# Gated feed-forward on one core: down products five tiles behind, an earlier turn of two tiles, another order of the first loads and of the warm-up

## The edit

- The down product in a slot is that of five tiles back (`before(i - 1, j)`), in every body from the third on. The last slot of the second body runs one down product, not two. The last slot of the last body, which had none, runs one.
- VectorE's result of a tile follows its down product, one slot later than before; the factor for the tile's next use (`row_results`) is computed right after it.
- SyncE stores the finished rows one slot later.
- In the last body VectorE turns tiles 28 and 29 between the two halves of h of the next tile, not behind them.
- The load of cond and the norm weights is first on ScalarE's queue; the first part of x moves from there to the head of SyncE's.
- Warm-up: three matmuls of 512 columns and two of 128 ahead of the cond products (four and five before), one of 512 behind each of the two cond products, and two of 128 behind both (three before).

```diff
--- before.py
+++ after.py
@@ -32,7 +32,7 @@
 
 FP16_BIAS = 1536.0
 ROUND_FP16 = ROUND + 0x6600
-WARM_LONG, WARM_SHORT, WARM_BETWEEN = 4, 5, 3
+WARM_LONG, WARM_SHORT, WARM_LAST = 3, 2, 2
 RSQRT_SEED = float(0x5F3759DF)
 RSQRT_STEPS = 3
 
@@ -285,14 +285,16 @@
                                                                                       r=QUADS, g=QUADS))\
                         .then_inc(turned[j], 16)
 
-            def body(i, first, load, last):
+            def body(i, first, load, last, late_row=True):
                 for j in range(TILES):
                     by_tensor = last and j >= TILES - 2
                     if not by_tensor:
                         store_blocks(i, j, not first)
 
-                    if j % per_batch == 1 and not first:
-                        store_row((i - 1) * ROWS + j // per_batch)
+                    if j == 0 and late_row:
+                        store_row((i - 1) * ROWS - 1)
+                    if j == per_batch and not first:
+                        store_row((i - 1) * ROWS)
                     if load and j == 1:
                         load_rows(i + 2)
                         load_columns(i + 2)
@@ -300,8 +302,8 @@
                         gather_blocks(i * TILES + j, j, not first)
 
 
-            sp.dma_start(cond_norm_sb[:, :], cond_norm_t).then_inc(cond_loaded, 16)
-            sp.dma_start(xt_sb[:, 0, 1, 0:TOK], x_cols[0, :, 1, 0:TOK]).then_inc(xt_first_loaded[1], 16)
+            for k in range(K):
+                sp.dma_start(xt_sb[:, 0, k, 0:TOK], x_cols[0, :, k, 0:TOK]).then_inc(xt_first_loaded[k], 16)
             sp.dma_start(up_sb[:, 0, 1, :], up_t[:, 0, 1, :]).then_inc(up_first_loaded[1], 16)
             sp.dma_start(xt_sb[:, 0, :, TOK:body_tokens], x_cols[0, :, :, TOK:body_tokens]).then_inc(xt_loaded, 16)
             sp.dma_start(up_sb[:, 1, :, :], up_t[:, 1, :, :]).then_inc(up_loaded[0], 16)
@@ -311,12 +313,14 @@
             load_rows(1)
             sp.dma_start(down_sb[:, :, :], down_t).then_inc(down_loaded, 16)
             load_columns(1)
-            body(0, True, True, False)
-            with sp.Fori(1, bodies - 2) as i:
+            body(0, True, True, False, False)
+            body(1, False, True, False, False)
+            with sp.Fori(2, bodies - 2) as i:
                 body(i, False, True, False)
             body(bodies - 2, False, False, False)
             body(bodies - 1, False, False, True)
 
+            store_row(batches - ROWS - 1)
             store_row(batches - ROWS)
             for j in range(per_batch):
                 sp.wait_ge(y_done, (batches - 1) * per_batch + j + 1)
@@ -487,15 +491,15 @@
                     gate_half(i, j, 1)
 
                     if last and j == TILES - 1:
+                        down_product(*before(i - 1, j), True)
                         near_transposes()
                     elif second and j >= 1:
                         if j == 1:
                             pe.wait_ge(down_q_ready, 1)
                             pe.wait_ge(h_ready, HALVES * TILES)
-                        for n in range(j - 1, j if j < TILES - 1 else TILES):
-                            down_product(i - 1, n, n >= 2)
+                        down_product(i - 1, j - 1, j == TILES - 1)
                     elif not second:
-                        down_product(i - 1, j, True)
+                        down_product(*before(i - 1, j), True)
                     if last and j == TILES - 1:
                         last_val_half()
                     else:
@@ -509,7 +513,8 @@
             for k in range(K):
                 nc.tensor.matmul(scale_ps[k][:, 0:batches], norm_sb[:, k, :], cond_sb, start=True, stop=True)\
                     .then_inc(scale_ps_ready, 1)
-            warm_up(WARM_BETWEEN, P)
+                warm_up(1, BLOCK)
+            warm_up(WARM_LAST, P)
             first_body()
             body(1, False, True)
             with pe.Fori(2, last_body) as i:
@@ -643,7 +648,7 @@
                     if j == 2 and not last:
                         next_squares(i)
 
-            act.dma_start(xt_sb[:, 0, 0, 0:TOK], x_cols[0, :, 0, 0:TOK]).then_inc(xt_first_loaded[0], 16)
+            act.dma_start(cond_norm_sb[:, :], cond_norm_t).then_inc(cond_loaded, 16)
             act.dma_start(up_sb[:, 0, 0, :], up_t[:, 0, 0, :]).then_inc(up_first_loaded[0], 16)
             act.wait_ge(bias_ready, 1)
             nc.scalar.activation(gelu[:, 0, 0:1], round_bias[:, :], ACT.Gelu)
@@ -869,18 +874,20 @@
                 result(0, 2)
                 dve.wait_ge(y_done, 3)
                 row_results(2, 2)
-                result(0, 3)
 
             def body(i, last):
                 for j in range(TILES):
+                    early_turn = last and j in (1, 2)
                     h_half(i, j, 0)
-                    row_results((j - 1) % TILES, (j - 1) % TILES)
                     if j == 0:
                         scaled_parts(i, 1, True)
                     if j == per_batch and not last:
                         scaled_parts(i + 1, 0, True)
+                    if early_turn:
+                        turn_blocks(*before(i, j), True)
                     if last and j == TILES - 1:
 
+                        result(i - 1, j - 1)
                         dve.wait_ge(near_turned, 1)
                         nc.vector.tensor_scalar(end_h_q[:, 0, :, :].rearrange("p n t -> p (n t)"), last_turn_ps[0][:, :],
                                                 -FP16_BIAS, None, ALU.add).then_inc(near_h_q_ready, 1)
@@ -895,9 +902,14 @@
                         nc.vector.tensor_scalar(h_round[:, j % 2, BLOCK:FF], h[:, j % 2, BLOCK:FF],
                                                 quant[:, j:j + 1], ROUND_FP16, ALU.mult, ALU.add)\
                             .then_inc(last_rounded[1], 1)
+                        dve.wait_ge(y_done, i * TILES + j - TILES)
+                        row_results(j - 1, j - 1)
                     else:
-                        turn_blocks(*before(i, j), True)
-                        result(i - 1, j)
+                        if not early_turn:
+                            turn_blocks(*before(i, j), True)
+                        result(*before(i - 1, j))
+                        dve.wait_ge(y_done, i * TILES + j - TILES)
+                        row_results((j - 1) % TILES, (j - 1) % TILES)
 
             def down_weights_scale():
 
```

## What the kernel has to compute

```python
scale = cond @ norm_w.T + 1.0
ms = jnp.mean(x * x, axis=-1, keepdims=True)
h = x * (scale[:, None, :] * jax.lax.rsqrt(ms + EPS))
u = h @ up_w.T                                  # 256 -> 2 x 1024
val, gate = jnp.split(u, 2, axis=-1)
h = val * jax.nn.gelu(gate, approximate=False)
hq = act_quant(h)                               # per row: round(h * 127 / max|h|), scaled back
wq = weight_quant(down_w)                       # -1, 0, 1 times one scale
y = hq @ wq.T                                   # 1024 -> 256
return y + x
```

## Baseline

| | before |
|---|---|
| median of 3 runs | 225.66 us (224.43 to 226.59) |
| profiled execution: its time / its span | 224.79 us / 223.0 us |
| PE (TensorE matmul) busy | 213.2 us, 96% |
| DVE (VectorE) busy | 181.5 us, 81% |
| ACT (ScalarE) busy | 143.1 us, 64% |
| chain that ended last | PE 79%, DMA 8%, DVE 5%, SyncE's queue 4% |

### Its profile

One profiled execution on the slowest core, in us unless ns is written; L12 is line 12 of the kernel. 1 busy time (PEld: TensorE's weight loads), 2 busy tenths in 40 slices (PEclk: granted clock), 3 DMA queues, 4 the chain that ended last, 5 costly groups with the idle time before them and its releaser, 6 DMA issues.

```text
span 223.0 us, 4253 instructions
## 1 busy us (share of the span) xinstructions
PE 213.2 (96%) x1064; PEld 171.5 (77%) x1064; DVE 181.5 (81%) x413; ACT 143.1 (64%) x205; POOL 24.1 (11%) x121
## 2 busy tenths in 40 slices
PE   7999999995899999999999999999999999999965
PEld 4788888884788887888888887888888878888843
DVE  2779799999397987979797997979798897977943
ACT  3376999998156885558566785558666585556411
POOL 1000411003100041001300031000400032000000
PEclk9999999999999999999999999999999999999988
DMA  6991003934494539654765449443675435343442
GB/s 183 332 360 78 1 21 78 296 73 98 107 312 98 143 84 295 121 148 100 229 164 140 94 85 289 97 127 82 173 230 132 99 51 141 83 128 85 133 94 94
DMA packets 74827, 31.66 MB, mean 142 GB/s; under 512 B 64512, under 2 KB 65344, under 8 KB 74688
## 3 DMA queue, kind: packets, MB, share of 16 engines
q1 hardware_dynamic: 74528, 31.15, 52.0%
q10 hardware_dynamic: 288, 0.39, 0.5%
HBM read 19.47 MB, written 12.06 MB: 141 GB/s over the span
## 4 chain that ended last, share of the span: by engine, by line
PE 79%; DMA 8%; DVE 5%; SPq 4%; issue 2%; ACT 0%; ACTq 0%; DVEq 0%
PE val_ps L436 29%; PE gate_ps L436 28%; PE y_ps L462 10%; SPq L283 4%; DMA block_rows<-h_blocks 4%; PE gate_ps L392 4%; PE val_ps L392 2%; DMA h_q<-block_rows 2%; DMA up_sb<-up_t 2%; PE setup_ps L392 1%; PE spare_ps L392 1%; PE y_ps L392 1%; DVE h_blocks L798 1%; DVE absmax L750 1%; PE spare_ps L462 1%
## 5 line engine op out<-in xcount | busy, mean ns | idle before, releaser
L558 ACT ACTIVATE gelu<-gate_ps,rs 128x512 f32<-128x512 f32 x58 | 39.2, 677 | 57.0 <-PE gate_ps L436 54.2
L741 DVE TENSOR_TENSOR h<-val_ps,gelu 128x512 f32<-128x512 f32 x57 | 39.1, 686 | 20.8 <-PE val_ps L436 19.6
L436 PE MATMUL val_ps<-up_hi,xs_hi 128*128 128x512 f32 (+1 forms) x108 | 44.1, 408 | 0.0
L436 PE MATMUL val_ps<-up_hi,xs_lo 128*128 128x512 f32 (+1 forms) x108 | 42.1, 390 | 0.0
L436 PE MATMUL val_ps<-up_lo,xs_hi 128*128 128x512 f32 (+1 forms) x108 | 42.0, 389 | 0.0
L436 PE MATMUL gate_ps<-up_hi,xs_hi 128*128 128x512 f32 x108 | 42.0, 389 | 0.0
L436 PE MATMUL gate_ps<-up_lo,xs_hi 128*128 128x512 f32 x108 | 42.0, 389 | 0.0
L436 PE MATMUL gate_ps<-up_hi,xs_lo 128*128 128x512 f32 x108 | 42.0, 389 | 0.0
L577 ACT ACTIVATE h_int<-h_round 128x1024 bf16<-128x1024 f32 x30 | 40.9, 1363 | 1.0
L567 ACT ACTIVATE h_round<-h,round_bias,quant 128x1024 f32<-128x1024 f32 x28 | 34.9, 1246 | 1.8 <-DVE quant L784 1.6
L798 DVE STREAM_TRANSPOSE h_blocks<-h_int 128x512 int32<-128x512 int32 x30 | 33.3, 1110 | 0.4
(11 more groups left out here) (131 smaller groups left out, 238.3 us busy)
## 6 DMA issues: line engine op xcount, KB each, us to landing
block_rows<-h_blocks SPq DMA_DIRECT2D x30, 256.0 KB, 2.1
h_q<-block_rows SPq DMA_DIRECT2D x120, 64.0 KB, 2.6
x_sb<-x_rows SPq DMA_DIRECT2D x8, 512.0 KB, 3.8
y_rows<-x_sb SPq DMA_DIRECT2D x15, 256.0 KB, 2.1
xt_sb<-x_cols SPq DMA_DIRECT2D x7, 512.0 KB, 4.8
up_sb<-up_t SPq DMA_DIRECT2D x3, 512.0 KB, 7.8
down_sb<-down_t SPq DMA_DIRECT2D x1, 1024.0 KB, 5.8
up_sb<-up_t ACTq DMA_DIRECT2D x1, 256.0 KB, 3.5
```

The lines of the kernel that those rows point to most:

```text
L436: mm = nc.tensor.matmul(out[:, 0:columns.stop - columns.start], x_part, up_part[:, n, k, columns], start=(m == 0), stop=(m == len(every) - 1))
L558: nc.scalar.activation(gelu[:, gelu_slot(i, j, c), :], pair(i, j, c)[0][:, :], ACT.Gelu, scale=rs[:, j:j + 1]).then_inc(gelu_ready, 1)
L741: nc.vector.tensor_tensor(rows[:, columns], pair(i, j, c)[1][:, :], gelu[:, gelu_slot(i, j, c), :], ALU.mult)\
```

## A guess before measuring

TensorE, busy for 96% of the span, was taken to bound the kernel. From 225.66 us, 4.1 us in the middle, 3.1 at the end and 0.4 at the start were subtracted, giving 218.1 us, between 216.0 and 220.5 us.

## On the chip

Run time went down by 3.3%.

The median fell from 226.12 us (224.43 to 227.24) to 218.44 us (217.03 to 221.15), four runs of each. The ratio is 0.9674, with a 95% interval of 0.9617 to 0.973; 0.9674 x 226.12 is 218.7 us. Some executions of either kernel are disturbed and some per cent longer; ratios and counts leave them out. The profiled execution took 217.69 us, its span 215.9 us, 7.1 us less than the 223.0 us of before.

The account below looks back on a forecast made before the run.

Parts of the forecast that it names:

- 4.1 us in the middle: Second body: TensorE's 3.34 us wait for tile 3 goes and its 0.80 us product moves to the last body.
- 3.1 us at the end: Last body: 2.2 us wait and about 1.7 us for full clock credited, 0.8 us charged for the moved product.
- 0.4 us at the start: Warm-up: a denser one may bring the clock rise forward; 0.4 us gained after what takes it back.
- its part for the clock: Last body: about 1.7 us gained by tile 29's product and three groups of matmuls behind it at full clock.
- Two other steps: Last body: tile 29 lands about 3.5 us sooner, before TensorE asks for it; the moved product costs 0.8 us.
- the product that was charged as a cost: Last body: the down product that now stands ahead of the last val, charged 0.8 us.
- VectorE's parts would take back most of an earlier rise: Start: with the gathers of tiles 1 and 2, VectorE's parts take back most of an earlier clock rise.
- the gathers of tiles 1 and 2 would do so: Start: these gathers land just in time, so with VectorE's parts they take back most of an earlier clock rise.
- The way to a slower kernel that was named: First body: clock stays low, some 75 matmuls at 0.20 us more, about 233.5 us; slower by over 1%: 0.02.

## Afterwards

### Why the prediction was right

Forecast were 218.1 us (216.0 to 220.5) and three terms, 4.1 us in the middle, 3.1 us at the end, 0.4 us at the start. The median is 218.44 us, and the profiled spans give 4.41, 2.84 and -0.15 us.

The main cause of the outcome is that TensorE asks for tile 3 one slot later. Before, two down products stood in one slot of the second body (the catch-up), and TensorE sat idle for 3.34 us ahead of the second, until the gather had landed. In the changed kernel that wait is gone, although the gather is issued no sooner (at 52.36 us, 52.11 before), and the middle of the kernel is 192.26 - 187.85 = 4.41 us shorter. This part alone, with the old turn and the old start, takes 0.9764 of the time of before (0.9705 to 0.9823); when only the products were put back to four tiles behind, the ratio went back to 0.997 (0.9926 to 1.0014), where waits for late results, 1.4 us that this arrangement adds by itself, and in the profiled execution a fall of the clock that took 1.64 us, are part of what came back.

Point by point:

- The middle: "the wait goes and its product moves to the last body, 4.1 us". Right, and 0.3 us too small. The idle time in the profile is counted from the modelled end of the product ahead, which lies behind the moment when the next could have started. From start to start the catch-up took 57.49 - 52.30 = 5.19 us for two products, and one takes 0.80: 4.39 us.
- The clock in the middle was not in the sum. In the profiled execution of before, the wait of 3.34 us left the clock at 1.00 there; its mean clock of 0.991 comes from the end. In two of the runs that kept the catch-up, waits of 2.75 and 3.80 us in the same place were followed by a granted clock of 0.67 over the next 5.1 us, with matmuls 0.43 us apart, and in the first of them the slot behind the wait took 1.64 us more. Over whole executions the mean granted clock tells that it fell, but not in which of the two places: of 22 executions of before, 4 have 1.000 (spans 220.5 to 222.5 us), 14 have 0.991 or 0.992 (222.0 to 223.4) and 4 have 0.985 (222.8 to 223.9), while the three of the changed kernel all have 1.000 (215.2 to 217.4). So the change also takes away most falls of the clock, which one profile does not show; how often the clock of the kernel before fell in the middle, and what that cost it, stays open.
- The end: "tile 29 lands about 3.5 us sooner, the wait of 2.2 us and the low clock go, the moved product costs 0.8 us". The sum, 3.1 us, was close (2.84), and so was its part for the clock: from the start of tile 29's matmuls to the end the kernel before took 7.62 us and the changed one 5.95, 1.67 us less, where about 1.7 were credited. Two other steps were not, and their errors partly cancel, which is luck. Counted from the down product of the slot before the last, the turn of tile 29 began 4.45 - 0.88 = 3.57 us sooner, the store left only 5.72 - 3.14 = 2.58 us sooner, and the matmuls that need the tile could start only 12.41 - 11.24 = 1.17 us sooner, 0.41 us after TensorE asked for the tile and not before it. SyncE's one queue was still issuing the gather of tile 28 when the turn was done (until 201.66 us), and the store then took 205.04 - 201.85 = 3.2 us to the first gather issue in place of 2.15. The Trainium skill, on the page "DMA: Bandwidth & Descriptors", section "Anatomy of one DMA — SWDGE (gpsimd) path", says that DMA engines do not wait on semaphores, and that such a wait happens on the issuing sequencer before dispatch. The trace agrees: SyncE's queue waited for a block store to land ahead of all 30 gathers of the changed kernel (37.9 us in total), and whatever stands behind a gather on the queue stands too.
- What closed the rest of the gap is the product that was charged as a cost. It moved into the last slot, ahead of the place where TensorE had been idle for 2.18 us until tile 29 landed. With the early turn alone, and so without that product, TensorE still waited 0.74 us for the tile and the time from the product of the slot before the last to the end, the last stretch, was 16.91 us. In the changed kernel, with it, that stretch was 17.19 us, and 16.87 in the changed kernel with the first loads in their old order: the price is 0.3 us or less, not 0.8. With five tiles behind and the turns late, in two runs, the wait was 1.6 and 1.8 us, the clock stayed at 1.00 (in all eight executions of these two runs), and the last stretch took 18.62 and 18.81 us in place of 20.03: there the matmuls of tile 29 start later than before (12.72 and 12.88 us after that product, 12.41 before), and the full clock outweighs it. The early turn then gives 1.6 us more (18.81 to 17.19).
- The gain at the end hangs on the time of the stores, which the prediction did not look at. In one execution of the changed kernel with the old start the store of tile 28 held the queue for 4.48 us in place of 2.55; TensorE waited 2.22 us for tile 29 in spite of the early turn, and the granted clock was 0.50 in the 2.5 us behind.
- The start: "0.4 us gained". Not seen. With the denser warm-up the first product starts at 6.1 to 6.6 us, with the old one at 5.3 to 5.8, and the moment at which matmuls come 0.23 us apart varies more between executions of one kind of start (9.92 to 10.85 us for the matmul compared) than the two kinds differ. The forecast used one execution for a moment that is different in each. That VectorE's parts would take back most of an earlier rise was right in the execution where the rise came first: TensorE waited 0.7 us for them. That the gathers of tiles 1 and 2 would do so no run shows.
- The way to a slower kernel that was named, a clock that stays low through the first body, did not happen: in all eight profiled executions the matmuls are 0.23 us apart by 11.2 us.

### What to carry to other kernels

A wait for a transfer in a pipelined loop is cured as well by asking later as by sending sooner, if the buffers last for one slot more; look then for the slot in which the moved work fills another wait, since there it costs little. An earlier producer shortens the path only as far as the queue behind it is free: follow each step, turn, store, gather, landing, and not only the one that was moved. Where the transfer then lands just as it is asked for, one slower store brings the wait back. Price an idle stretch of TensorE by several executions, because the clock may or may not fall behind it.

### What the runs showed of the hardware that was not expected

The clock's fall does not follow the length of the wait alone. The granted clock was 0.54 in the 2.4 us behind an idle time of 2.18 us at the end of the kernel before, and stayed at 1.00 behind 3.34 us in the middle of that same execution; it was 0.67 in the 5.1 us behind waits of 2.75 and 3.80 us in two other runs, 0.50 in the 2.5 us behind 2.22 us in a third, and 1.00 behind 1.61 and 1.78 us. The Trainium skill, on the page "TensorE: Matmul & The Clock Gate", section "HAM oscillation — how this bites in real kernels", tells of a kernel in which waits for DMA throttled the clock again, so that the next matmuls start at the low level; the traces agree where the clock fell in the middle, with 0.43 us between matmuls of 512 columns there and 0.23 us elsewhere, but the wait of 3.34 us for a DMA was not followed by a fall.

At the very start the granted clock of the profile does not show the low level: it reads 1.00 from 5.4 to 10.7 us in the kernel before, while its matmuls of 512 columns are 0.43 us apart. There the distance of the matmuls is the row to read.
